# ScalarE copies a PSUM bank out ahead of the rotary step, and three chunks in four of the recurrent stage get one more FFN unit

## The chip, the cores and the metric

The kernel runs on the 8 NeuronCores of one Trainium2 chip, the same program on each, one batch element per core; the weights are the same for all. There is no exchange between cores. The metric is the device time in microseconds of the slowest core, from first to last instruction of one launch.

## The reference, cut to what matters

Input `x` has shape (8, 2048, 2048); 16 heads of 128; the FFN width is 5632 and its three weights are integers 0 to 255 with a scale per row.

```python
xn = layernorm(x)
q, k, v = xn @ Wq, xn @ Wk, xn @ Wv            # per head, 128 wide
q, k = rope(q), rope(k)                        # halves [xe*c - xo*s, xe*s + xo*c]
beta = clip(sigmoid(xn @ Wg + bg), 0.8, 0.9995)
pq, pk = elu(q) + 1, elu(k) + 1
for t in range(L):                             # per head
    S = S * beta[t] + outer(pk[t], v[t])
    z = z * beta[t] + pk[t]
    y[t] = (pq[t] @ S) / (pq[t] . z + 1e-6)
s = y @ Wo + bo
W = (wq - 128) * scale                         # for gate, up, down
ffn = (silu(xn @ Wgate.T) * (xn @ Wup.T)) @ Wdown.T
out = x + s * silu(ffn)
```

## The kernel before, in words

The program is one list of instructions per engine, written in program order; every operation names the buffers it reads and writes (`reads=`, `writes=`), and waits (semaphores) are made from these names: a writer waits for the last writer and for every reader named since. Each engine runs its own list strictly in order: PE (`pe`), DVE (`ve`), ACT (`se`), POOL (`ge`) and SP (`sp`); DMAs are issued in the same lists. So a buffer named among the reads of an operation that doesn't touch it still makes a wait.

*Stage 1* (to about 440 us) normalises x, stores it as bf16 and loads it back transposed as `xnT`, which stays on chip. Six preps of FFN weights run beside it.

*Prep* (`emit_prep`, lines L337 to L353). POOL issues a load that turns 2 MB of integers into bf16 (`raws<-wqg` or `raws<-wqu`, L340; 1.4 MB for `raws<-wqd`), DVE subtracts 128 and multiplies by the scale in place (L346, four operations, or one for `wqd`), POOL issues the store to memory (L351). There are two `raws` slots and 38 preps: 11 gate and 11 up in turn, then 16 down ("wd").

*Stage 2* (440 to about 1457 us): for each of four blocks of 512 columns the projections q, k and v, in this order; for each 16 tiles of 128 tokens. A tile is 16 matmuls into PSUM bank `m % 6` (L572; L563 for the first tile). A v tile is copied out by ACT (L582). A q or k tile goes through the rotary step and `elu + 1`:
- ACT copies the two halves of each head in swapped order into `swp` (L593, L596), from PSUM;
- DVE multiplies the PSUM bank by the cosines into `tmp` (L599); its reads name the bank and `swp`;
- POOL multiplies `swp` in place by the signed sines (L604), DVE adds it (L610), takes the minimum with 0 (L613), ACT takes `exp` (L616), DVE joins the two (L618) and scales (L625), SP stores;
- for k, POOL also makes a second output, `ob<-tmp,r_tm` (L641).

`swp`, `tmp`, `mnb` have four slots each. At the start of each projection POOL issues the 16 loads of the next projection's weights (L386).

*Stage 3* (1457 to about 3727 us): for each of 4 groups of 4 heads a loop over 16 chunks of 128 tokens, with the recurrence in chunk form, and with FFN units in between. An FFN unit (`emit_ffn(1)`) is 16 gate matmuls into bank 6 (L714), `silu` on ACT (`gsb`, L719), 16 up matmuls into bank 7 (L722), their product `gub` and its store. The product of an odd-numbered unit is one DVE operation that reads bank 7 (L735); of an even one ACT copies bank 7 out (`upsb`, L728) and POOL multiplies (L731). There are 176 units, 8 to a span of weights, which SP loads transposed (`wgT` L685, `wuT` L693) a span ahead.

One turn of the loop, `c`: in even turns one prep; loads of `vch` and `hch` from ACT's queue; `phase_A(c)`, four small matmuls into bank 0 (even) or 6 (odd, L781) and their mask on DVE (`Am`, L787); a unit; then `phase_rest` of chunk `c - 1`: numerator matmuls (L803, L808), a unit, denominator (L817, L821), `dsb` on DVE (L826), a transpose (L832), `rrow` on ACT (L835), four matmuls that spread it (L838), `ytb` on DVE (L846), a unit, the state matmuls (L853, L858), the state update on DVE (L866, L869, L873, L876) and its bf16 copy `st_b` on ACT (L880). After the loop `phase_rest` of the last chunk follows. At the start of each group SP loads `qTg` and `kTg`, which first wait for the last reader of the group before. What is left of the units comes after the four groups; here the 176 are used up in chunk 10 of the last group.

```python
for c in range(NC):
    ...
    phase_A(c)
    emit_ffn(1)
    if c > 0:
        phase_rest(g, c - 1)
phase_rest(g, NC - 1)
```

A barrier ends stages 2 and 3. *Stage 4* (3727 us to the end) multiplies by Wo and Wdown and writes the output; the change leaves it as it is.

Of the kernel before, what the change touches and what calls it, by code (L numbers as in the profile page):

```python
# [6 lines left out]
F32 = mybir.dt.float32  # L7
BF16 = mybir.dt.bfloat16
I32 = mybir.dt.int32
AF = mybir.ActivationFunctionType  # L10
# [182 lines left out]
def build_program(cfg: Cfg):  # L193
# [36 lines left out]
    with contextlib.ExitStack() as st:  # L230
        P = Prog(nc, st)

        def sb(name, shape, dt, stack=st, **kw):
            if cfg.flat:
                stack = st
            return stack.enter_context(nc.sbuf_tensor(name, shape, dt, **kw))
# [13 lines left out]
        pb = [st.enter_context(nc.psum_tensor(f"pb{i}", [128, 512], F32)) for i in range(8)]  # L250
        pbB = P.bufs("pb", 8)

        constsB = P.buf("consts")
# [31 lines left out]
        for h in range(16):  # L285
# [5 lines left out]
             reads=[selB], writes=[selB])  # L291
        for hl in range(4):
# [3 lines left out]
                 writes=[selB])  # L296
        P.op("ve", lambda e: e.tensor_scalar(out=sel4[:], in0=sel4[:], scalar1=0.0,
                                             scalar2=None, op0=ALU.is_equal),
             reads=[selB], writes=[selB])
# [83 lines left out]
        def load_wslot_group(w_h, nb, sl):  # L383
            for j in range(2):
# [9 lines left out]
              writes=[wgbB], sem="dwg")  # L394
# [8 lines left out]
        with contextlib.ExitStack() as s1:  # L403
# [6 lines left out]
            for m in range(MT):  # L410
# [4 lines left out]
                      writes=[xbB], sem=f"dx{sl}")  # L415
                P.op("ve", lambda e, xb=xb, stt=stt: e.reduce_sum(stt[:, 0:1], xb[:], axis=AX.X),
                     reads=[xbB], writes=[sttB])
                P.op("se", lambda e, xb=xb, xn=xn, stt=stt: e.activation(
                    xn[:], xb[:], AF.Square, accum_out=stt[:, 1:2]),
                    reads=[xbB], writes=[xnB, sttB])  # L420
# [3 lines left out]
                     reads=[sttB], writes=[sttB])  # L424
                P.op("ve", lambda e, stt=stt: e.tensor_tensor(stt[:, 3:4], stt[:, 2:3], stt[:, 2:3],
                                                              ALU.mult),
                     reads=[sttB], writes=[sttB])
# [3 lines left out]
                     reads=[sttB], writes=[sttB])  # L431
# [3 lines left out]
                     reads=[sttB], writes=[sttB])  # L435
                P.op("se", lambda e, stt=stt: e.activation(stt[:, 5:6], stt[:, 4:5], AF.Sqrt),
                     reads=[sttB], writes=[sttB])
                P.op("ve", lambda e, stt=stt: e.reciprocal(stt[:, 6:7], stt[:, 5:6]),
                     reads=[sttB], writes=[sttB])
# [3 lines left out]
                    reads=[xbB, sttB], writes=[xnB])  # L443
# [3 lines left out]
                if (m + 1) * 128 == (hh + 1) * LH:  # L447
# [6 lines left out]
                        writes=[xnTB[hh]], sem=f"dxnt{hh}")  # L454
        P.barrier()

        with contextlib.ExitStack() as s2:
# [53 lines left out]
            def emit_beta_tail(hh2):  # L511
                CPH2 = NC // NBH
                c0 = hh2 * CPH2
                alast = aT[:].rearrange("h (c j) -> h c j", j=C)[:, c0:c0 + CPH2, C - 1]
                for h in range(H):
                    P.mm_group([(lambda e, h=h, alast=alast, CPH2=CPH2: e.matmul(
                        pb[2][0:128, (h % 4) * CPH2:(h % 4) * CPH2 + CPH2],
                        selt[0:H, h * 128:(h + 1) * 128], alast,
                        start=True, stop=True))],
                        reads=[selB, aTB], writes=[pbB[2]])  # L520
                    P.op("ve", lambda e, h=h, c0=c0, CPH2=CPH2: e.tensor_copy(
                        aC_all[:].rearrange("p (c h2) -> p c h2", h2=H)[:, c0:c0 + CPH2, h],
                        pb[2][0:128, (h % 4) * CPH2:(h % 4) * CPH2 + CPH2]),
                        reads=[pbB[2]] + [beta_cB[c] for c in range(c0, c0 + CPH2)],
                        writes=[beta_cB[c] for c in range(c0, c0 + CPH2)])
                for c in range(c0, c0 + CPH2):
                    P.op("ve", lambda e, c=c: e.tensor_tensor(r_tm[:, c * H:(c + 1) * H],
                                                              ainv_tm[:, c * H:(c + 1) * H],
                                                              aC_all[:, c * H:(c + 1) * H],
                                                              ALU.mult),  # L530
                         reads=[beta_cB[c]], writes=[beta_cB[c]])

            emit_beta_half(0)
            for c0 in range(NC // NBH):
                emit_beta_chunk(c0)
            emit_beta_tail(0)
            swp = [sb(f"swp{i}", [128, 512], F32, stack=s2) for i in range(4)]
            tmp1 = [sb(f"tmp1{i}", [128, 512], F32, stack=s2) for i in range(4)]
            mnb_ = [sb(f"mnb{i}", [128, 512], F32, stack=s2) for i in range(4)]
# [8 lines left out]
            for nb, pname, w_h in projseq:  # L548
# [5 lines left out]
                    for m in range(MT):  # L554
# [26 lines left out]
                        if pname == "v":  # L581
# [5 lines left out]
                                reads=[obB], writes=[v_spB[m][nb]], sem=f"dvs{m % 2}")  # L587
                            continue
                        pp = m % 4
                        swp_, t1_, mn_ = swp[pp], tmp1[pp], mnb_[pp]  # L590
                        pq4 = pb[pbank][:, 0:512].rearrange("p (h x j) -> p h x j", h=4, x=2)
                        s4 = swp_[:].rearrange("p (h x j) -> p h x j", h=4, x=2)
                        P.op("se", lambda e, pq4=pq4, s4=s4: e.activation(s4[:, :, 0, :],  # L593
                                                                         pq4[:, :, 1, :], AF.Copy),
                             reads=[pbB[pbank]], writes=[swpB[pp]])
                        P.op("se", lambda e, pq4=pq4, s4=s4: e.activation(s4[:, :, 1, :],  # L596
                                                                         pq4[:, :, 0, :], AF.Copy),
                             reads=[pbB[pbank]], writes=[swpB[pp]])
                        P.op("ve", lambda e, pq4=pq4, m=m, t1_=t1_: e.tensor_tensor(  # L599
                            t1_[:].rearrange("p (h x j) -> p h x j", h=4, x=2), pq4,  # L600
                            cosb[:, m * 64:(m + 1) * 64][:, None, None, :]
                            .broadcast_to([128, 4, 2, 64]), ALU.mult),
                            reads=[pbB[pbank], swpB[pp], constsB], writes=[tmp1B[pp]])
                        P.op("ge", lambda e, m=m, swp_=swp_: e.tensor_tensor(  # L604
                            swp_[:].rearrange("p (h j) -> p h j", h=4),
                            swp_[:].rearrange("p (h j) -> p h j", h=4),
# [47 lines left out]
        with contextlib.ExitStack() as s3:  # L654
# [103 lines left out]
            for g in range(NG):  # L758
# [34 lines left out]
                def phase_rest(g, c):  # L793
# [21 lines left out]
                    for hl in range(HG):  # L815
# [65 lines left out]
                        st_b[:, g * HG * 129:(g + 1) * HG * 129],  # L881
                        st_f[:, g * HG * 129:(g + 1) * HG * 129], AF.Copy),
                        reads=[stfB], writes=[stbB])

                for c in range(NC):
                    sl = c % 2
# [238 lines left out]
```

How the kernel before makes its waits and increments, by code:

```python
        def thunk(engine, waits=waits, fn=fn, semh=semh, n_inc=n_inc):  # L114
            for sh, v in waits:
                engine.wait_ge(sh, v)
            fn(engine).then_inc(semh, n_inc)
# [10 lines left out]
        def thunk(engine, waits=waits, fns=tuple(fns), semh=semh):  # L128
            for sh, v in waits:
                engine.wait_ge(sh, v)
            last = None
            for f in fns:
                last = f(engine)
            last.then_inc(semh, 1)
# [14 lines left out]
        def thunk(engine, waits=waits, fns=tuple(fns), semh=semh):  # L149
            for sh, v in waits:
                engine.wait_ge(sh, v)
            for f in fns:
                f(engine).then_inc(semh, 16)
# [13 lines left out]
                def thunk(engine, pend=tuple(pend)):  # L167
                    for sh, v in pend:
                        engine.wait_ge(sh, v)
# [6 lines left out]
        def thunk(engine, semh=semh, v=v):  # L176
            engine.wait_ge(semh, v)
```

## Time and profile before

| | us |
|---|---|
| timed runs, two | 5173.09 and 5088.71, median 5130.9 |
| the profiled execution's own time | 5053.77 |
| its span, slowest core (core 5) | 5052.2 (cores 4985.4 to 5052.2) |
| stage 2 in it, 440 to 1457 | 1017 |
| stage 3 in it, 1457 to 3727 | 2270 |
| PE, DVE, ACT, POOL busy, of the span | 3303.8 (65%), 991.3 (20%), 528.0 (10%), 640.3 (13%) |

Busy time counts the instructions of an engine and not its waits; PE's is that of pipelined matmuls. What a stage costs is read from what the engines wait for in it, so the rows below are waits, timelines of single tiles and chunks, and the chain of work that ended last, followed back from the end. In the row of a timeline the number in brackets is the time that the engine stood idle ahead of the instruction, and what ended it.

### The profile page before, as it was taken

What the parts mean: (1) busy time and instruction counts of PE and PEld (TensorE: products, weight loads), DVE (VectorE), ACT (ScalarE), POOL (GpSimd) and SP (SyncE); (2) the same over time, 40 slices, a digit from 0 to 9 for tenths busy, and PEclk for the clock granted to TensorE, in tenths of its full rate; (3) what the DMA queues carried; (4) which work ended last, traced back from release to release, by engine and by line L of the source; (5) the groups of instructions that cost most, each with busy time, mean ns of one, the idle gap of its engine ahead of it and who ended that gap; (6) DMA issues with size and microseconds to landing.
All of it is one profiled execution on the core that took longest, in us unless ns stands there. A gap on an engine that the chain in (4) does not pass through costs nothing.

```text
span 5052.2 us, 44308 instructions; the slowest of 8 cores (4985.4 to 5052.2 us)
## 1 busy us (share of the span) xinstructions
PE 3303.8 (65%) x15056; PEld 1492.1 (30%) x15056; DVE 991.3 (20%) x1702; ACT 528.0 (10%) x1021; POOL 640.3 (13%) x721
## 2 busy tenths in 40 slices
PE   0003777868643777767886788868834888638888
PEld 0001332323221333323333333323421333213333
DVE  1233435353511111111111111111110000000000
ACT  0110122222210111101110111101100000000000
POOL 0101243333410000000000000000010000200000
PEclk9997899999877888888998888878957999869999
DMA  7761132323258354364435333254067444673443
GB/s 152 162 165 35 37 78 46 74 48 71 50 115 174 89 119 95 85 135 96 101 84 119 92 89 84 78 117 97 30 100 133 119 128 122 125 135 107 122 126 93
DMA packets 698814, 508.59 MB, mean 101 GB/s; under 512 B 428000, under 2 KB 630752, under 8 KB 692448
## 3 DMA queue, kind: packets, MB, share of 16 engines
q0 software_dynamic: 69360, 181.49, 16.9%
q1 hardware_dynamic: 459760, 162.73, 15.5%
q10 hardware_dynamic: 169472, 161.52, 11.8%
q8 instruction: 125, 2.05, 0.2%
q14 instruction: 97, 0.79, 0.1%
HBM read 337.83 MB, written 176.16 MB: 102 GB/s over the span
## 4 chain that ended last, share of the span: by engine, by line
PE 46%; DMA 17%; DVE 11%; SPq 8%; POOL 7%; issue 6%; ACT 3%; ACTq 1%; DVEq 1%; POOLq 0%
PE pb L714 11%; PE pb L722 11%; PE pb L1038 10%; SPq L984 5%; PE pb L963 5%; PE pb L572 4%; DMA raws<-wqg 4%; DMA raws<-wqu 3%; DMA raws<-wqd 3%; POOL swp L604 3%; DMA yTm<-yt_sp 2%; DMA xb<-x 2%; PE pb L838 2%; DVE tmp L618 2%; DVE tmp L610 2%
## 5 line engine op out<-in xcount | busy, mean ns | idle before, releaser
L714 PE MATMUL pb<-xnT,wgT 128*128 128x512 bf16 x2816 | 774.1, 438 | 140.1 <-DVE Am L787 107.8
L722 PE MATMUL pb<-xnT,wuT 128*128 128x512 bf16 x2816 | 690.7, 402 | 217.0 <-DVE gub L735 199.1
L572 PE MATMUL pb<-ws,xnT 128*128 128x512 bf16 x2880 | 662.7, 391 | 115.4 <-DVE tmp L599 115.3
L1038 PE MATMUL pb<-wdT,guTm 128*128 128x512 bf16 x2464 | 534.1, 379 | 0.0
L722 PEld LDWEIGHTS pb<-xnT,wuT 128*128 128x128 bf16 x2816 | 286.7, 102 | 596.3 <-issue 300.9
L714 PEld LDWEIGHTS pb<-xnT,wgT 128*128 128x128 bf16 x2816 | 299.0, 110 | 547.8 <-issue 331.5
L572 PEld LDWEIGHTS pb<-ws,xnT 128*128 128x128 bf16 x2880 | 284.1, 100 | 492.3 <-issue 185.6
L963 PE MATMUL pb<-wos,yTm 128*128 128x512 bf16 x960 | 272.3, 454 | 165.2 <-DMA yTm<-yt_sp 165.2
L1038 PEld LDWEIGHTS pb<-wdT,guTm 128*128 128x128 bf16 x2464 | 241.1, 98 | 290.7
L731 POOL TENSOR_TENSOR gub<-upsb,gsb 128x512 bf16<-128x512 bf16 x88 | 101.1, 1149 | 1507.8 <-ACT upsb L728 1507.8
L469 PE MATMUL pb<-xnT,wgb 128*16 128x512 bf16 x64 | 19.4, 470 | 409.4 <-DMA xnT<-xn_sp 395.0
L1051 POOL TENSOR_TENSOR gtl<-gtl,xtl 128x512 f32<-128x512 f32 x64 | 81.3, 1271 | 1171.8 <-DVE gtl L1048 729.8
L719 ACT ACTIVATE gsb<-pb 128x512 bf16<-128x512 f32 x176 | 105.1, 597 | 1174.5 <-PE pb L714 779.6
L604 POOL TENSOR_TENSOR swp<-swp,ssgn 128x512 f32<-128x512 f32 x128 | 162.5, 1269 | 373.6 <-DVE tmp L599 373.6
L735 DVE SCALAR_TENSOR_TENSOR gub<-pb,gsb 128x512 bf16<-128x512 f32 x88 | 60.6, 688 | 736.2 <-PE pb L821 487.7
L963 PEld LDWEIGHTS pb<-wos,yTm 128*128 128x128 bf16 x960 | 106.4, 113 | 331.2 <-issue 259.6
L1048 DVE TENSOR_TENSOR gtl<-gtl,stl 128x512 f32<-128x512 f32 x64 | 46.0, 721 | 760.6 <-ACT gtl L1045 514.4
L1028 PE MATMUL pb<-wdT,guTm 128*128 128x512 bf16 x352 | 95.9, 440 | 140.1 <-DMA wdT<-wd_sp 139.5
L1045 ACT ACTIVATE gtl<-pb 128x512 f32<-128x512 f32 x64 | 38.2, 597 | 1275.9 <-DMA guTm<-gu_sp 481.1
L616 ACT ACTIVATE mnb<-mnb 128x512 f32<-128x512 f32 x128 | 80.5, 629 | 590.4 <-DVE mnb L613 590.4
L838 PE MATMUL pb<-rrow,sel 4*128 4x128 f32 x512 | 94.1, 337 | 70.9 <-ACT rrow L835 70.9
L969 DVE TENSOR_TENSOR s_out<-pb,boW 128x512 f32<-128x512 f32 x64 | 44.3, 692 | 465.0 <-PE pb L963 386.0
(107 smaller groups left out, 2114.4 us busy)
## 6 DMA issues: line engine op xcount, KB each, us to landing
guTm<-gu_sp ACTq DMA_DIRECT2D x64, 704.0 KB, 9.8
raws<-wqg POOLq DMA_DIRECT2D x11, 2048.0 KB, 19.4
wg_sp<-raws POOLq DMA_DIRECT2D x11, 2048.0 KB, 7.7
raws<-wqu POOLq DMA_DIRECT2D x11, 2048.0 KB, 15.4
wu_sp<-raws POOLq DMA_DIRECT2D x11, 2048.0 KB, 9.3
gu_sp<-gub ACTq DMA_DIRECT2D x176, 128.0 KB, 2.0
raws<-wqd POOLq DMA_DIRECT2D x16, 1408.0 KB, 11.9
wd_sp<-raws POOLq DMA_DIRECT2D x16, 1408.0 KB, 5.5
```

The lines of the kernel that those rows point to most:

```text
L572: P.mm_group([(lambda e, k=k, m=m, sl=sl, pbank=pbank: e.matmul(pb[pbank][:, 0:512], xnT[:, k * L + m * 128:k * L + (m + 1) * 128], wslot[ ...
L604: P.op("ge", lambda e, m=m, swp_=swp_: e.tensor_tensor(swp_[:].rearrange("p (h j) -> p h j", h=4), swp_[:].rearrange("p (h j) -> p h j", h=4),
L610: P.op("ve", lambda e, t1_=t1_, swp_=swp_: e.tensor_tensor(t1_[:], t1_[:], swp_[:], ALU.add), reads=[tmp1B[pp], swpB[pp]], writes=[tmp1B[pp]])
L618: P.op("ve", lambda e, t1_=t1_, mn_=mn_: e.scalar_tensor_tensor(out=t1_[:], in0=t1_[:], scalar=0.0, in1=mn_[:], op0=ALU.max, op1=ALU.add), ...
L714: P.mm_group([(lambda e, k=k, t=t, tb=tb, sl=sl: e.matmul(pb[6][:, 0:512], wgT[sl][:, k * FS + t * 128:k * FS + (t + 1) * 128], xnT[:, k * ...
L719: P.op("se", lambda e, ii=ii: e.activation(gsb[ii][:], pb[6][:, 0:512], AF.Silu), reads=[pbB[6]], writes=[gsbB[ii]])
L722: P.mm_group([(lambda e, k=k, t=t, tb=tb, sl=sl: e.matmul(pb[7][:, 0:512], wuT[sl][:, k * FS + t * 128:k * FS + (t + 1) * 128], xnT[:, k * ...
L731: P.op("ge", lambda e, ii=ii: e.tensor_tensor(gub[ii][:], upsb[ii][:], gsb[ii][:], ALU.mult), reads=[upsbB[ii], gsbB[ii]], writes=[gubB[ii]])
L838: P.mm_group([(lambda e, hl=hl, rrow_=rrow_: e.matmul(pb[4][:, hl * 128:(hl + 1) * 128], sel4[0:HG, hl * 128:(hl + 1) * 128], rrow_[:], st ...
L963: P.mm_group([(lambda e, k=k, msl=msl, sl=sl, pbank=pbank: e.matmul(pb[pbank][:, 0:512], yTm[msl][:, k * 128:(k + 1) * 128], woslot[sl][:, ...
L984: (lambda e, kh=kh, n2=n2, j=j: e.dma_start(wdT[j][:, kh * DDS:(kh + 1) * DDS], wd_sp[n2 * DDS:(n2 + 1) * DDS, kh * 128:(kh + 1) * 128], t ...
L1038: e.matmul(pb[pbank][:, 0:DDS], guTm[msl][:, kh * 256 + mi * 128:kh * 256 + (mi + 1) * 128], wdT[j][:, kh * DDS:(kh + 1) * DDS], start=(kh ...
```

## The change

Part 1, stage 2: for a q or k tile ACT first copies the whole PSUM bank to a new SBUF buffer `qf` (two slots of 128x512 f32). The two swap copies and DVE's cosine multiply read `qf` in place of the bank. The multiply no longer names `swp` among its reads.

Part 2, stage 3: `phase_rest(g, c)` emits one more FFN unit at its end where `c % 4` is not 3, so a group hands out 60 units instead of 48, as long as there are any.

```diff
--- before.py
+++ after.py
@@ -534,6 +534,8 @@
             for c0 in range(NC // NBH):
                 emit_beta_chunk(c0)
             emit_beta_tail(0)
+            qf = [sb(f"qf{i}", [128, 512], F32, stack=s2) for i in range(2)]
+            qfB = P.bufs("qf", 2)
             swp = [sb(f"swp{i}", [128, 512], F32, stack=s2) for i in range(4)]
             tmp1 = [sb(f"tmp1{i}", [128, 512], F32, stack=s2) for i in range(4)]
             mnb_ = [sb(f"mnb{i}", [128, 512], F32, stack=s2) for i in range(4)]
@@ -587,20 +589,24 @@
                                 reads=[obB], writes=[v_spB[m][nb]], sem=f"dvs{m % 2}")
                             continue
                         pp = m % 4
-                        swp_, t1_, mn_ = swp[pp], tmp1[pp], mnb_[pp]
-                        pq4 = pb[pbank][:, 0:512].rearrange("p (h x j) -> p h x j", h=4, x=2)
+                        qp = m % 2
+                        qf_, swp_, t1_, mn_ = qf[qp], swp[pp], tmp1[pp], mnb_[pp]
+                        P.op("se", lambda e, pbank=pbank, qf_=qf_: e.activation(
+                            qf_[:], pb[pbank][:, 0:512], AF.Copy),
+                            reads=[pbB[pbank]], writes=[qfB[qp]])
+                        pq4 = qf_[:].rearrange("p (h x j) -> p h x j", h=4, x=2)
                         s4 = swp_[:].rearrange("p (h x j) -> p h x j", h=4, x=2)
                         P.op("se", lambda e, pq4=pq4, s4=s4: e.activation(s4[:, :, 0, :],
                                                                          pq4[:, :, 1, :], AF.Copy),
-                             reads=[pbB[pbank]], writes=[swpB[pp]])
+                             reads=[qfB[qp]], writes=[swpB[pp]])
                         P.op("se", lambda e, pq4=pq4, s4=s4: e.activation(s4[:, :, 1, :],
                                                                          pq4[:, :, 0, :], AF.Copy),
-                             reads=[pbB[pbank]], writes=[swpB[pp]])
+                             reads=[qfB[qp]], writes=[swpB[pp]])
                         P.op("ve", lambda e, pq4=pq4, m=m, t1_=t1_: e.tensor_tensor(
                             t1_[:].rearrange("p (h x j) -> p h x j", h=4, x=2), pq4,
                             cosb[:, m * 64:(m + 1) * 64][:, None, None, :]
                             .broadcast_to([128, 4, 2, 64]), ALU.mult),
-                            reads=[pbB[pbank], swpB[pp], constsB], writes=[tmp1B[pp]])
+                            reads=[qfB[qp], constsB], writes=[tmp1B[pp]])
                         P.op("ge", lambda e, m=m, swp_=swp_: e.tensor_tensor(
                             swp_[:].rearrange("p (h j) -> p h j", h=4),
                             swp_[:].rearrange("p (h j) -> p h j", h=4),
@@ -881,6 +887,8 @@
                         st_b[:, g * HG * 129:(g + 1) * HG * 129],
                         st_f[:, g * HG * 129:(g + 1) * HG * 129], AF.Copy),
                         reads=[stfB], writes=[stbB])
+                    if c % 4 != 3:
+                        emit_ffn(1)
 
                 for c in range(NC):
                     sl = c % 2
```

The lines move down by 6 in stage 2 behind the copy and in stage 3, and by 8 behind it. The lists of instructions show three places. Numbers behind a name are its slot or bank.

ACT, the first two q tiles of stage 2, before and then now (L593, L596 are L599, L602; L616 is L622):

```order
L593 ACTIVATE swp0<-pb0 128x4x64
L596 ACTIVATE swp0<-pb0 128x4x64
L616 ACTIVATE mnb0<-mnb0 128x512
L593 ACTIVATE swp1<-pb1 128x4x64
L596 ACTIVATE swp1<-pb1 128x4x64
L616 ACTIVATE mnb1<-mnb1 128x512
```

```order
L594 ACTIVATE qf0<-pb0 128x512
L599 ACTIVATE swp0<-qf0 128x4x64
L602 ACTIVATE swp0<-qf0 128x4x64
L622 ACTIVATE mnb0<-mnb0 128x512
L594 ACTIVATE qf1<-pb1 128x512
L599 ACTIVATE swp1<-qf1 128x4x64
L602 ACTIVATE swp1<-qf1 128x4x64
L622 ACTIVATE mnb1<-mnb1 128x512
```

Each tile has one instruction more on ACT, it stands behind the `exp` of the tile before, and it alone reads the bank.

DVE, group 0, from the end of `phase_rest(0)` to `dsb` of chunk 1 (L346 is the prep of turn 2; L866 to L876 are L872 to L882, L787 is L793, L735 is L741, L826 is L832), before and then now:

```order
L866 TENSOR_TENSOR st_f<-st_f,aC_all 128x4x128
L869 TENSOR_TENSOR st_f<-st_f,pb5 128x4x128
L873 TENSOR_TENSOR st_f<-st_f,aC_all 128x4
L876 TENSOR_TENSOR st_f<-st_f,pb2 128x4
L346 TENSOR_SCALAR raws1<-raws1,su_sb 128x2048 x4
L787 TENSOR_TENSOR Am0<-pb0,maskf 128x512
L735 SCALAR_TENSOR_TENSOR gub0<-pb7,gsb0 128x512
L826 TENSOR_SCALAR dsb1<-pb2 128x4
```

```order
L872 TENSOR_TENSOR st_f<-st_f,aC_all 128x4x128
L875 TENSOR_TENSOR st_f<-st_f,pb5 128x4x128
L879 TENSOR_TENSOR st_f<-st_f,aC_all 128x4
L882 TENSOR_TENSOR st_f<-st_f,pb2 128x4
L741 SCALAR_TENSOR_TENSOR gub0<-pb7,gsb0 128x512
L346 TENSOR_SCALAR raws1<-raws1,su_sb 128x2048 x4
L793 TENSOR_TENSOR Am0<-pb0,maskf 128x512
L741 SCALAR_TENSOR_TENSOR gub0<-pb7,gsb0 128x512
L832 TENSOR_SCALAR dsb1<-pb2 128x4
```

The added unit is the fifth, an odd one, and its product on DVE stands ahead of the prep; behind the prep stand, as before, `Am`, one product and `dsb`. That product was of the unit right behind the prep; it is now of the second unit behind it, and the one between them ends on ACT and POOL.

POOL, the last preps (wd) of the program, from turn 0 of the last group, before and then now (L731 is L737):

```order
L340 DMA raws1<-wqd 128x5632
L351 DMA wd_sp<-raws1 128x5632
L731 TENSOR_TENSOR gub1<-upsb1,gsb1 128x512 x2
L340 DMA raws0<-wqd 128x5632
L351 DMA wd_sp<-raws0 128x5632
L731 TENSOR_TENSOR gub1<-upsb1,gsb1 128x512 x3
L340 DMA raws1<-wqd 128x5632
```

```order
L737 TENSOR_TENSOR gub1<-upsb1,gsb1 128x512 x3
L340 DMA raws1<-wqd 128x5632
L351 DMA wd_sp<-raws1 128x5632
L340 DMA raws0<-wqd 128x5632
L351 DMA wd_sp<-raws0 128x5632
L340 DMA raws1<-wqd 128x5632
L351 DMA wd_sp<-raws1 128x5632
```

Products stood between a prep's store and the next prep's load; in the last group there are none now.

## Rows read from the trace of the kernel before

**Rows 1.** Windows: stage 3 (columns: length, busy us and count per engine, PEclk, DMA share, GB/s)

```profile
1457.00:3727.00 2270.00, 1617.05 (x8000) 769.37 (x8000) 369.26 (x682) 247.00 (x458) 142.28 (x152) 0.83 0.44 100
```

**Rows 2.** Waits: us in total, times, longest us

```profile
POOL swp L604 <- DVE tmp L599: 373.6, 62, 57.7
...
PE pb L714 <- DVE Am L787: 107.8, 30, 18.9
```

**Rows 3.** Timeline, one q tile (columns: start us, us, engine, line, operation, count, idle before)

```profile
753.82 0.63 ACT L616 ACTIVATE mnb<-mnb 128x512 f32<-128x512 f32 x1 [4.35 <-DVE mnb L613]
...
754.81 0.38 ACT L596 ACTIVATE swp<-pb 128x256 f32<-128x256 f32 x1
...
756.02 0.68 DVE L599 TENSOR_TENSOR tmp<-pb,cosb 128x512 f32<-128x512 f32 x1
756.85 1.26 POOL L604 TENSOR_TENSOR swp<-swp,ssgn 128x512 f32<-128x512 f32 x1 [4.46 <-DVE tmp L599]
...
759.53 0.63 ACT L616 ACTIVATE mnb<-mnb 128x512 f32<-128x512 f32 x1 [4.34 <-DVE mnb L613]
```

**Rows 4.** Timeline, one k tile

```profile
635.45 0.63 ACT L616 ACTIVATE mnb<-mnb 128x512 f32<-128x512 f32 x1 [4.46 <-DVE mnb L613]
...
637.04 0.69 DVE L625 TENSOR_TENSOR ob<-tmp,ainv_tm 128x512 bf16<-128x512 f32 x1 [0.17 <-DVE tmp L618]
637.14 1.50 POOL L641 TENSOR_TENSOR ob<-tmp,r_tm 128x512 bf16<-128x512 f32 x1 [3.11 <-DVE tmp L618]
...
638.60 1.26 POOL L604 TENSOR_TENSOR swp<-swp,ssgn 128x512 f32<-128x512 f32 x1
...
641.27 0.63 ACT L616 ACTIVATE mnb<-mnb 128x512 f32<-128x512 f32 x1 [4.45 <-DVE mnb L613]
```

**Rows 5.** Timeline, POOL at the change from q to k

```profile
832.43 8.53 POOL L386 DMA_DIRECT2D ws<-wv  x16
```

**Rows 6.** Groups by line: ACT's copy from PSUM in the v projection

```profile
L582 ACT ACTIVATE ob<-pb 128x512 bf16<-128x512 f32 x64 | 38.0, 596 | 136.9 <-PE pb L572 69.8 <-DMA v_sp<-ob 47.4 <-DMA kh_sp<-ob 19.5
```

**Rows 7.** Timeline of stage 3, from a prep's load to the following chunk

```profile
2937.90 1.15 POOL L731 TENSOR_TENSOR gub<-upsb,gsb 128x512 bf16<-128x512 bf16 x1 [19.82 <-ACT upsb L728]
2938.01 1.06 DVE L873 TENSOR_TENSOR st_f<-st_f,aC_all 128x4 f32<-128x4 f32 x1
...
2951.12 1.69 DVE L346 TENSOR_SCALAR raws<-raws,sd_sb 128x5632 bf16<-128x5632 bf16 x1 [11.71 <-DMA raws<-wqd]
...
2954.15 6.27 PE L722 MATMUL pb<-xnT,wuT 128*128 128x512 bf16 x16 [5.91 <-DVE gub L735]
...
2977.17 0.17 DVE L873 TENSOR_TENSOR st_f<-st_f,aC_all 128x4 f32<-128x4 f32 x1
```

**Rows 8.** Chain that ended last, stage 3: start us, us, what

```profile
1624.61 15.31 DMA raws<-wqu
...
2071.63 16.27 DMA raws<-wqu
...
2798.52 12.86 DMA raws<-wqd
...
3211.92 11.02 DMA raws<-wqd
...
3575.18 0.22 PE pb L853 x4
...
3575.73 3.45 PE pb L714 x16
...
3633.12 0.22 PE pb L853 x4
...
3681.88 0.64 ACT st_b L880
...
3726.46 0.64 ACT st_b L880
```

**Rows 9.** Timeline, SP: the gate weights' 16 transposing loads of one span

```profile
2933.51 26.45 SPq L685 DMA_TRANSPOSE wgT<-wg_sp  x16
```

## The prediction

> **What bounds the kernel now.** I went from the stage windows to the waits, then to the timeline of one tile or one chunk, and last to the chain that ended last. No engine is full. In stage 3 PE is busy 1617 of 2270 us at a granted clock of 0.83 [rows 1], and what it lacks is waits on short hand-overs.
>
> Stage 2, q tiles: successive `exp`s (L616) start 5.72 us apart (753.82, 759.53). POOL's sign multiply L604 starts at 756.85, although the second swap copy (L596) ends at 755.19; it starts 0.15 after the end of DVE's L599 (756.02 + 0.68) [rows 3], and the waits name L599 62 times, 373.6 us [rows 2]. The reason is in the code: L599 lists the swap buffer among its reads although it doesn't read it, so L604, which overwrites that buffer, waits for it. k tiles: 5.83 us apart, and there L604 starts when POOL's own L641 ends (637.14 + 1.50) [rows 4]. So a q tile is set by ACT, DVE, POOL, DVE in turn, a k tile by POOL's two operations in that chain. PE needs 3.45 us for a tile's 16 matmuls [rows 8] and waits.
>
> Stage 3: every second chunk begins with a preparation ("prep"): POOL issues a load, and DVE, in order, stands until it lands. In one such pair POOL's `gub` ends at 2939.05 and the load follows; DVE's L346 starts at 2951.12 after 11.71 idle; PE works on to 2948.24 and stands 5.91 us, since L722 needs bank 7, which DVE has not read [rows 7]. On the chain, six pairs with 2 MB loads take 2071.63 - 1624.61 = 447.0 us, 74.5 each; six with wd loads 3211.92 - 2798.52 = 413.4, 68.9 each; a pair with no prep 3633.12 - 3575.18 = 57.9 [rows 8]. A prep thus costs 16.6 us (2 MB) or 11 us (wd). Near the end, chunks without FFN units: five take 3726.46 - 3681.88 = 44.6, 8.9 each [rows 8].
>
> **Part 1, the copy to `qf`.** ACT gains 128 copies of 0.596 us (L582 has the same source and size [rows 6]); it is idle over half of each tile, but they lie between `exp` and the swaps, on the chain. For q: the swaps end 1.37 after `exp` starts [rows 3]; the copy puts 0.6 and a hand-over of 0.1 ahead of them, and 0.2 leads to POOL, so L604 could start at about 2.3 instead of 3.03. That alone gives -0.72 a tile.
>
> But L599 now has two SBUF inputs (`qf` and `cosb`) where it had one and a PSUM bank. What that does beside POOL is shown twice. DVE's L873 (two SBUF inputs, 128x4) takes 0.17 us alone and 1.06 when it starts during POOL's L731, ending with it at 2939.07 [rows 7]. And L641, started 0.10 after L625 (two SBUF inputs), ends 0.91 after L625 does [rows 4]: its 1.50 seems to hold a wait. So I take it that the second of two such operations stands until the first is done. In q, L599 still starts 2.20 after `exp` (behind L625 on DVE) and ends at 2.88; L604 stands from 2.3 to then and needs 0.9 more: it ends at 3.80 instead of 4.29. Gain 0.49 a tile. The Trainium skill ("SBUF — State Buffer", Who interferes with whom) says so: a DVE instruction with two SBUF inputs and a GpSimd instruction that reads SBUF exclude each other for the whole instruction. Trace and rule agree, by the 1.06 us. By it alone the sum is as here.
>
> In k, DVE's L625 and L599 follow each other just when POOL wants L641 and L604. If POOL comes in between, L599 ends at 3.87 instead of 2.88, L604 at 4.80 instead of 4.41: +0.39. If L599 goes first, L641 ends at 3.87 and L604 at 5.09: +0.68. I take +0.5, near the middle, as nothing shows which goes first.
>
> Counts: the first tile of each q projection is set by POOL issuing the next weights (8.53 us [rows 5]), so 15 + 15 + 15 + 10 = 55 q tiles: -27. 64 k tiles: +32. A PSUM bank comes free when the copy ends (about 1.15 after `exp`) instead of L599 (2.88); PE waits for that only at the head of each v projection, 1.7 x 4 = -7. Part 1: -2 us; bounds -47 (no exclusion: 55 x 0.72, and the 7) to +37 (k +0.68, q nothing).
>
> **Part 2, one more FFN unit in three chunks of four.** There are 176 units. At three a chunk they last to chunk 10 of the last group; now group 2 uses the last, and all of group 3 (plus two chunks) runs bare. A unit costs PE two halves of 3.45, 6.9 us, wherever it stands [rows 8], so nothing is gained by moving it but cover.
>
> *Preps with cover.* Odd-numbered units end on DVE, even ones on ACT and POOL. Before, six units a pair: the unit ahead of a prep was always even, its POOL multiply ahead of the load. Now 5, 13, 35 or 43 units of the group are out at chunks 2, 4, 10, 12: the extra unit ahead of the prep is odd, so POOL issues the load one unit earlier in PE's work, and the next unit frees bank 7 through ACT, not DVE. PE's work after the load grows from 9.2 us by 6.9 (the extra unit), 3.45 (the up half that was blocked) and 0.4 to 20.0. What it must outlast for wd: 12.1 from `gub` to L346, 1.7 multiply [rows 7], then POOL's store issue, a `gub` of 1.15, ACT's DMA and `gsb`, DVE's `gub`: 18. Covered, so those 6 pairs lose their 11 us: -66. With 2 MB, the loads of [rows 8] take 15.3 and 16.3 us, and four multiplies do what one does here: about 24, so 4 to 5 us stay: 6 x -12 = -72. What is late next there is that backlog behind POOL's store. Bounds: 0 (DVE still blocks) and -166 (all gone).
>
> *Preps without.* At chunks 6, 8, 14 the count is even: as before, less the state matmuls, now ahead of the unit: 9 x 0.7 = +6. At chunk 0 the wait for `kTg` hides the prep, before and now.
>
> *Group 3.* No `gub` stands between the loads on POOL any more, so each load is issued when the prep before it is done, a pair (18 us) ahead: three of 11 us shrink to their 2 us of DVE: -27.
>
> *`Am`.* In odd chunks PE's next gate waits 3.2 us for `Am` behind DVE's state update (107.8 us, 30 times [rows 2]). In 12 of them a unit now stands between the two, leaving about 1.2: -24.
>
> *The bare tail.* A chunk with three units costs (57.9 - 41.4) / 2 = 8.25 beyond the units, a bare one 8.9: 12 more, +8. At the last group change the unit that covered 7 us of the wait for `kTg` is gone: +7. Queues: SP's span loads (the gate's 16 take 26.45 us [rows 9], the up's as many follow) come once in 8 units, every 75 to 80 us instead of 92 to 99, so they stay covered; the `vch` loads on ACT's queue keep their place at the chunk's start.
>
> Part 2: -138 + 6 - 27 - 24 + 15 = -168.
>
> **Sum.** 5053.8 (the profiled execution) - 2 - 168 = 4884. The two timed runs lie 35 and 119 us above it (median 5130.9), so I say 4900. Changes under about 2% (100 us) can't be told from none here.
>
> **Rivals.**
> 1. The DVE and POOL exclusion does not touch L599 (its small inputs differ from L873's): part 1 -47, total 4839. For: no row shows L599 with two SBUF inputs. Against: the 1.06 us row.
> 2. The stalls move but stay: after the extra unit PE meets the same blocked DVE, for instance because `gub`, `gsb` and `dsb` queue up behind POOL's store. Then -138 is 0, and 5054 - 2 - 30 = 5022, no difference. For: all four engines are in order, and one blocked store holds ACT too. Against: the 20 us against 18 above.
> 3. k tiles lose the full 0.68 and q gains nothing (L604 comes first and L599 stands behind it): part 1 +37, total 4923.
> 4. Slower: denser span transposes lengthen the prep loads. Each extra us costs about 21 us (9 + 12 pairs), so from about 8 us more per load all is lost; at 13 more (29 us) it is 5053.8 - 170 + 273 = 5157. For: load and transposes share the 16 DMA engines, and the loads of [rows 8] already differ. Against: those engines are 0.44 busy in this stage [rows 1].
>
> That the added calls do nothing is excluded by the order: the units are there.
>
> **How the numbers follow.** My forecast 60%; rival 1, 11%; rival 2, 18%; rival 3, 7%; rival 4, 4%. The range, 4800 to 5015: below, rival 1 with another 45 from pairs fully covered; above, most of rival 2 and the timed runs' offset. Faster by over 2%: nine tenths of my forecast, rivals 1 and most of 3, 0.73; within 2%: rival 2 and the rest, 0.22; slower 0.05.
>
> **What would show it.** q tiles about 5.2 us and k tiles about 6.3 us apart; L604 longer than 1.27 in q, or L599 far over 0.69 in k. The waits of DVE's L346 on wd loads shrunk in group 3 to nothing; pairs without a stall of L722 at chunks 2, 4, 10, 12; 16 bare chunks of some 9 us ahead of the barrier. I am wrong if q tiles fall to 5.0 with k at 5.83, if pairs at chunks 4 and 12 still show PE standing 6 us, or if a bare chunk takes over 12 us.

## The result and the profile after

The changed kernel takes 4969.4 us (median of 11 runs, 4916.5 to 5280.3) against 5130.9 (median of 10). The ratio is 0.9715, with a 95% interval of 0.9677 to 0.9754, so about 144 us of 5054 are gone. Executions in which the cores of one die were granted a lower clock are left out of the ratio; a little of the same shows in stage 4 of the profiled one, which the change doesn't touch, where cores 0 and 1 took 1358 and 1373 us at a clock of 0.81 to 0.82 and the others 1300 to 1317 at 0.83 to 0.85. The forecast was 4900, with a range of 4800 to 5015. The profiled execution took 4951.1 us, its slowest core 4949.6.

In the rows below the cosine multiply is L605 (was L599), POOL's sign multiply L610 (L604), DVE's scaling L631 (L625), k's POOL scaling L647 (L641), the gate and up matmuls L720 and L728 (L714, L722), the A matmuls L787 (L781). L340, L346 and L351, the load, the scaling and the store of a preparation, keep their numbers.

First the windows of the slowest core, stage 3 and then stage 4, which answer to [rows 1]:

```profile
1450.20:3577.00 2126.80, 1555.19 (x8000) 768.92 (x8000) 368.37 (x682) 247.00 (x457) 142.45 (x153) 0.83 0.47 106
3577.00:4949.60 1372.60, 957.13 (x3840) 400.88 (x3840) 89.42 (x128) 38.23 (x64) 115.88 (x130) 0.81 0.52 119
```

Stage 3 was 2270 us long and is 2127. What follows compares stages 2 and 3 on all eight cores, and not the spans of whole executions. Stage 2 is counted from ACT's first copy of a tile to the first preparation's load behind it, stage 3 from there to the load of `boW`:

| us, mean of 8 cores (lowest to highest) | before | after |
|---|---|---|
| stage 2 | 1006.5 (1002.3 to 1008.2) | 1006.3 (1004.1 to 1014.5) |
| stage 3 | 2254.3 (2231.7 to 2273.8) | 2119.5 (2093.5 to 2146.2) |

So the gain of 135 us lies in stage 3, and part 1 comes to nothing, as forecast (-2). The waits of the slowest core answer to [rows 2]; two more rows from before come first:

```profile
PE pb L722 <- DVE gub L735: 199.1, 24, 14.4
...
PE pb L781 <- DMA kTg<-kt_sp: 134.1, 4, 57.2
```

and now:

```profile
POOL swp L610 <- ACT swp L602: 328.5, 61, 56.5
...
PE pb L787 <- DMA kTg<-kt_sp: 173.8, 4, 57.5
...
PE pb L728 <- DVE gub L741: 78.6, 9, 14.6
...
PE pb L720 <- DVE Am L793: 63.8, 24, 20.0
```

POOL's sign multiply no longer waits for DVE but for the swap copies. PE's stall of the up matmuls on `gub` has gone from 199.1 us in 24 waits to 78.6 in 9, the one for `Am` from 107.8 in 30 to 63.8 in 24. The wait for `kTg` has grown from 134.1 to 173.8.

**A q tile and a k tile.** The timeline of a q tile, which answers to [rows 3]:

```profile
812.58 0.63 ACT L622 ACTIVATE mnb<-mnb 128x512 f32<-128x512 f32 x1 [3.24 <-DVE mnb L619]
...
814.35 0.42 ACT L602 ACTIVATE swp<-qf 128x256 f32<-128x256 f32 x1
814.78 0.69 DVE L605 TENSOR_TENSOR tmp<-qf,cosb 128x512 f32<-128x512 f32 x1
814.91 1.68 POOL L610 TENSOR_TENSOR swp<-swp,ssgn 128x512 f32<-128x512 f32 x1 [3.75 <-ACT swp L602]
...
818.01 0.63 ACT L622 ACTIVATE mnb<-mnb 128x512 f32<-128x512 f32 x1 [3.25 <-DVE mnb L619]
```

L605 starts 2.20 after `exp`, as forecast. L610 starts 0.13 after it and takes 1.68 instead of 1.26: it ends at 816.59, 4.01 after `exp`, and the tiles are 5.43 apart (before 5.72). And a k tile, which answers to [rows 4]:

```profile
833.21 0.63 ACT L622 ACTIVATE mnb<-mnb 128x512 f32<-128x512 f32 x1 [7.58 <-DVE mnb L619]
...
834.84 1.56 POOL L647 TENSOR_TENSOR ob<-tmp,r_tm 128x512 bf16<-128x512 f32 x1 [3.05 <-DVE tmp L624]
...
835.42 1.53 DVE L605 TENSOR_TENSOR tmp<-qf,cosb 128x512 f32<-128x512 f32 x1
...
836.36 1.71 POOL L610 TENSOR_TENSOR swp<-swp,ssgn 128x512 f32<-128x512 f32 x1
...
839.49 0.63 ACT L622 ACTIVATE mnb<-mnb 128x512 f32<-128x512 f32 x1 [4.09 <-DVE mnb L619]
```

POOL's L647 comes first. L605 starts during it, stands until it is done (1.53 instead of 0.69), and the next, L610, stands in its turn for L605. Tiles are 6.28 apart (before 5.83).

**A preparation with cover, and one without.** The first is that of chunk 2 of group 2 (chunks counted from 0), the second that of chunk 6; both answer to [rows 7]:

```profile
2881.35 1.15 POOL L737 TENSOR_TENSOR gub<-upsb,gsb 128x512 bf16<-128x512 bf16 x1 [18.25 <-ACT upsb L734]
...
2882.44 0.59 POOL L340 DMA_DIRECT2D raws<-wqd  x1
...
2891.08 3.62 PE L728 MATMUL pb<-xnT,wuT 128*128 128x512 bf16 x16
...
2893.16 1.69 DVE L346 TENSOR_SCALAR raws<-raws,sd_sb 128x5632 bf16<-128x5632 bf16 x1 [4.66 <-DMA raws<-wqd]
...
2898.44 3.62 PE L728 MATMUL pb<-xnT,wuT 128*128 128x512 bf16 x16
...
3021.67 0.59 POOL L340 DMA_DIRECT2D raws<-wqd  x1
...
3033.40 1.69 DVE L346 TENSOR_SCALAR raws<-raws,sd_sb 128x5632 bf16<-128x5632 bf16 x1 [18.07 <-DMA raws<-wqd]
...
3036.43 6.35 PE L728 MATMUL pb<-xnT,wuT 128*128 128x512 bf16 x16 [5.84 <-DVE gub L741]
```

At chunk 2 PE runs through both up groups without a wait, while DVE stands 4.66 us at L346. At chunk 6 DVE stands 18.07 us and PE 5.84 behind it, and the matmuls after the stall take 6.35 instead of 3.62.

The same over all of stage 3, from the timelines of all cores: a chunk is counted from its first A matmul to the next chunk's, and from each length 6.9 us are taken for every FFN unit in it, so that before and after can be set side by side (mean of 8 cores):

| chunk, group 2, us without its units | 2 | 3 | 4 | 5 | 6 | 7 | 8 | 9 | 10 | 11 | 12 | 13 | 14 |
|---|---|---|---|---|---|---|---|---|---|---|---|---|---|
| before | 16.9 | 9.8 | 15.8 | 10.2 | 15.1 | 9.7 | 15.4 | 9.9 | 16.8 | 9.5 | 15.4 | 9.1 | 16.5 |
| after | 5.6 | 7.2 | 6.2 | 10.5 | 16.8 | 9.7 | 16.8 | 10.2 | 6.7 | 8.8 | 5.1 | 10.3 | 16.0 |

Before, each of these chunks has three units; after, four, but three in chunks 4, 8 and 12. Chunks 2, 4, 10 and 12 get 10 us shorter each; 6, 8 and 14 stay as long as they were.

### The profile page after: what moved, and what is told of

It is laid out like the page before. It is cut to its first block, busy times and chain, and to the rows that moved or that the text cites. A ratio compares the mean times of both kernels' runs of the same rounds, so it can differ in the third digit from the quotient of the medians.

```text
span 4949.6 us, 44185 instructions; the slowest of 8 cores (4842.6 to 4949.6 us)
## 1 busy us (share of the span) xinstructions
PE 3273.3 (66%) x15056; PEld 1498.8 (30%) x15056; DVE 1041.4 (21%) x1702; ACT 612.5 (12%) x1149; POOL 691.8 (14%) x721
## 4 chain that ended last, share of the span: by engine, by line
PE 47%; DMA 15%; SPq 9%; DVE 9%; POOL 7%; issue 7%; ACT 4%; ACTq 1%; DVEq 0%; POOLq 0%
PE pb L720 11%; PE pb L1046 11%; PE pb L728 11%; SPq L992 5%; PE pb L971 5%; POOL swp L610 4%; PE pb L574 4%; DMA raws<-wqu 4%; DMA raws<-wqg 3%; DMA yTm<-yt_sp 3%; PE pb L844 2%; DMA xb<-x 2%; DVE tmp L616 2%; SPq L766 1%; DMA raws<-wqd 1%
## 5 line engine op out<-in xcount | busy, mean ns | idle before, releaser
L720 PE MATMUL pb<-xnT,wgT 128*128 128x512 bf16 x2816 | 724.5, 416 | 97.2 <-DVE Am L793 63.8
L728 PE MATMUL pb<-xnT,wuT 128*128 128x512 bf16 x2816 | 656.8, 388 | 95.1 <-DVE gub L741 78.6
L1046 PE MATMUL pb<-wdT,guTm 128*128 128x512 bf16 x2464 | 571.2, 397 | 0.0
L720 PEld LDWEIGHTS pb<-xnT,wgT 128*128 128x128 bf16 x2816 | 286.0, 105 | 465.7 <-issue 222.4
L728 PEld LDWEIGHTS pb<-xnT,wuT 128*128 128x128 bf16 x2816 | 279.7, 100 | 445.1 <-issue 127.2
L737 POOL TENSOR_TENSOR gub<-upsb,gsb 128x512 bf16<-128x512 bf16 x88 | 101.3, 1151 | 1264.8 <-ACT upsb L734 1264.6
L610 POOL TENSOR_TENSOR swp<-swp,ssgn 128x512 f32<-128x512 f32 x128 | 214.1, 1673 | 328.5 <-ACT swp L602 328.5
L741 DVE SCALAR_TENSOR_TENSOR gub<-pb,gsb 128x512 bf16<-128x512 f32 x88 | 60.7, 690 | 621.0 <-PE pb L827 235.1
L1036 PE MATMUL pb<-wdT,guTm 128*128 128x512 bf16 x352 | 93.0, 430 | 140.3 <-DMA wdT<-wd_sp 139.7
L605 DVE TENSOR_TENSOR tmp<-qf,cosb 128x512 f32<-128x512 f32 x128 | 139.5, 1090 | 140.1 <-ACT qf L594 140.1
L844 PE MATMUL pb<-rrow,sel 4*128 4x128 f32 x512 | 106.6, 370 | 62.8 <-ACT rrow L841 62.8
## 6 DMA issues: line engine op xcount, KB each, us to landing
raws<-wqg POOLq DMA_DIRECT2D x11, 2048.0 KB, 19.2
raws<-wqu POOLq DMA_DIRECT2D x11, 2048.0 KB, 16.2
raws<-wqd POOLq DMA_DIRECT2D x16, 1408.0 KB, 11.9
```

Source lines behind the costliest of these rows:

```text
L610: P.op("ge", lambda e, m=m, swp_=swp_: e.tensor_tensor(swp_[:].rearrange("p (h j) -> p h j", h=4), swp_[:].rearrange("p (h j) -> p h j", h=4),
L720: P.mm_group([(lambda e, k=k, t=t, tb=tb, sl=sl: e.matmul(pb[6][:, 0:512], wgT[sl][:, k * FS + t * 128:k * FS + (t + 1) * 128], xnT[:, k * ...
L728: P.mm_group([(lambda e, k=k, t=t, tb=tb, sl=sl: e.matmul(pb[7][:, 0:512], wuT[sl][:, k * FS + t * 128:k * FS + (t + 1) * 128], xnT[:, k * ...
L737: P.op("ge", lambda e, ii=ii: e.tensor_tensor(gub[ii][:], upsb[ii][:], gsb[ii][:], ALU.mult), reads=[upsbB[ii], gsbB[ii]], writes=[gubB[ii]])
L844: P.mm_group([(lambda e, hl=hl, rrow_=rrow_: e.matmul(pb[4][:, hl * 128:(hl + 1) * 128], sel4[0:HG, hl * 128:(hl + 1) * 128], rrow_[:], st ...
L1046: e.matmul(pb[pbank][:, 0:DDS], guTm[msl][:, kh * 256 + mi * 128:kh * 256 + (mi + 1) * 128], wdT[j][:, kh * DDS:(kh + 1) * DDS], start=(kh ...
```

## The experiments

Theory A: a preparation is covered if the FFN unit ahead of its load ends on DVE. Then POOL, which runs its operations in order, issues the load a unit earlier, and the next unit frees bank 7 through ACT, not through the blocked DVE. The extra units only change the count, odd or even, at four of seven chunks. The theory has two halves, the earlier load and the bank freed by ACT; no run takes them apart. Rival theory B: it is the extra PE work between load and stall that covers. For part 1: the longer POOL and DVE operations come from two SBUF inputs on DVE, or, as rival, from the copies and swaps on ACT.

**1. Each part by itself.** `p1_only` leaves the added call out:

```diff
-                    if c % 4 != 3:
-                        emit_ffn(1)
```

> The changed kernel without the added emit_ffn: stage 2 as changed, stage 3 as before. Theory (part 1 is two opposite terms that cancel): stage 2 lasted 1006.5 us on the mean of the cores before and 1006.3 after, with q tiles 5.43 and k tiles 6.28 us apart; so a ratio of 1.00 to the kernel before, within 0.5%, and stage 3 at about 2254. Rival (part 1 gives something that stage 2 does not show, such as an earlier start of stage 3): 20 to 50 us, ratio 0.990 to 0.996.

`p2_only` adds this call to the kernel before, and nothing else.

> The kernel before with the added emit_ffn alone. Theory (part 2 carries the whole gain, the parts are independent): ratio about 0.972, stage 3 at about 2120 us as after, q tiles 5.72 and k tiles 5.83 apart. Rival (the two parts help each other): a smaller gain, ratio 0.980 or more.

`p1_only` comes to a ratio of 1.0036 (0.9953 to 1.0119), with stage 2 at 1003.7 (mean of 8 cores). Its stage 3, 2254 expected, is 2266.5 (2231.6 to 2329.7): six cores lie at 2232 to 2269, as before, and cores 2 and 3 at 2314 and 2330, for which no cause was looked for. `p2_only` has q tiles 5.72 and k tiles 5.83 apart, stage 2 at 1007.5 and stage 3 at 2123.6 (2090.9 to 2158.8), against 2119.5 for both parts; no ratio is given for it, and the stage is what counts here. One row of the waits of each, first `p1_only`, where the 24 stalls are back:

```profile
PE pb L728 <- DVE gub L741: 246.1, 24, 17.8
```

and `p2_only`, where only 9 are left:

```profile
PE pb L722 <- DVE gub L735: 77.8, 9, 13.0
```

Part 2 carries the whole gain; part 1 costs and gives the same.

**2. Only the turns.** `turns_swapped` is the kernel before with one comparison changed, and no unit moved:

```diff
-                    if cur["ffn"] % 2 == 0:
+                    if cur["ffn"] % 2 == 1:
```

> The kernel before with one comparison changed: odd-numbered units now end on ACT and POOL, even ones on DVE; no unit is moved. So the unit ahead of every preparation ends on DVE, POOL issues the load one unit earlier, and the next unit frees bank 7 through ACT. Theory A (which engine the unit ahead of the load ends on is what covers it, the extra unit only turned that round at 4 of 7 places): the stall of the up matmuls on gub goes at all 24 preparations inside groups, 10 of 2 MB at about 9.8 us and 14 of wd at about 10.4 us as measured in the changed kernel, so 5054 - 244 = about 4810, ratio 0.95. Theory B (the 6.9 us of extra PE work between preparation and blocked wait is what covers it): PE meets the blocked DVE a little later, at the transpose after the den matmuls, and loses there what it won; 5054 within 40, ratio 0.99 to 1.01.

Stage 3 takes 2005.3 us (1966.4 to 2026.5), 249 less than before, and its slowest core is faster there than the fastest of the changed kernel. On core 4, stage 3 in the windows, then the waits of DVE for wd loads:

```profile
1448.10:3459.50 2011.40, 1535.00 (x8000) 744.27 (x8000) 368.57 (x682) 247.10 (x457) 142.42 (x153) 0.87 0.52 112
```

```profile
DVE raws L346 <- DMA raws<-wqd: 0.3, 1, 0.3
```

The waits have no row at all of L722 for `gub`. One preparation in the timeline (chunk 2 of group 2):

```profile
2625.52 0.59 POOL L340 DMA_DIRECT2D raws<-wqd  x1
...
2640.90 1.69 DVE L346 TENSOR_SCALAR raws<-raws,sd_sb 128x5632 bf16<-128x5632 bf16 x1
...
2641.79 3.62 PE L722 MATMUL pb<-xnT,wuT 128*128 128x512 bf16 x16
```

The load is out 15.4 us before DVE comes to L346, which starts without a wait. Theory A is confirmed and B falls: with not one unit added, all 24 stalls are gone, those of the 2 MB loads too. Swapping one comparison is worth 249 us in this stage, the change under study 135.

That 249 meets the expected 244 is in part luck. By the chunk lengths, taken as above, the 24 preparations gave 296 us: 15.4 each with 2 MB, where 9.8 were expected because the changed kernel had won so much, and 10.1 each with wd. Of these, 28 us were lost again at the group changes and 16 in the odd chunks. The whole kernel took 4886.9 us in the profiled execution, where about 4810 were expected; cores 0 and 1 took 1419 and 1403 us in stage 4, which the edit doesn't touch, and the others 1301 to 1328.

**3. The same units, other turns.** For these runs all transposing loads were replaced by plain loads of the same blocks, here for `wgT` (`xnT`, `wuT`, `qTg`, `kTg` and `wdT` alike), so that they multiply other numbers; they are compared with each other alone.

```diff
-                        wgT[sl][:, k * FS:(k + 1) * FS],
-                        wg_sp[s * FS:(s + 1) * FS, k * 128:(k + 1) * 128], transpose=True))
+                        wgT[sl][:, k * FS:(k + 1) * FS].rearrange("p (a d) -> p a d", d=128),
+                        wg_sp[s * FS:(s + 1) * FS, k * 128:(k + 1) * 128].rearrange("(a p) d -> p a d", p=128)))
```

`plain_after` is the changed kernel in this form:

> The changed kernel with every transposing load (xnT, wgT, wuT, qTg, kTg, wdT) replaced by a plain load of the same 128x128 blocks, untransposed: the products are of other numbers, the work of PE, ACT, DVE and POOL is the same. It is the base for the three runs beside it, and no time of it is set against the kernel before. Expected of stage 3 by the theory that the pairs are set by units and preparations alone: the up matmuls stand for gub at chunks 6, 8 and 14 of groups 0 to 2 (5 to 13 us each), and nowhere else; the wait for kTg is another, as plain loads take another time. If the transposes had a share in which pairs are covered, stalls would show at chunks 2, 4, 10 and 12 too, or none at all.

`plain_swapped` adds the swapped comparison of experiment 2:

> As plain_after, with the units' turns swapped. Theory A (what counts is the engine that the unit ahead of the load ends on): the pairs change places: the up matmuls stand for gub at chunks 2, 4, 10 and 12 (11 to 12 us with 2 MB, 5 to 6 with wd) and not at chunks 6, 8 and 14; 12 preparations lose their cover and 9 win it, so stage 3 is some 30 us longer than in plain_after. Theory B (what counts is the amount of PE work between): the stalls stay at chunks 6, 8 and 14 and stage 3 is the same.

`plain_turns` makes every unit ahead of a preparation end on DVE:

```diff
-            def emit_ffn(n):
+            def emit_ffn(n, dve=None):
...
-                    if cur["ffn"] % 2 == 0:
+                    on_dve = cur["turn"] % 2 == 1 if dve is None else dve
+                    cur["turn"] += 1
+                    if not on_dve:
...
-                        emit_ffn(1)
+                        emit_ffn(1, dve=True if c % 2 == 0 else None)
...
                         emit_preps_until(cur["prep"] + 1)
+                        cur["turn"] = 0
```

> As plain_after, with the extra units, and the unit ahead of every preparation made to end on DVE (turns start anew at each preparation, the extra unit ahead of one always ends on DVE). Theory A: the 9 preparations at chunks 6, 8 and 14 lose their stall as well, 9 x 10 = 90 us of stage 3 against plain_after, and it stands 0 to 20 us from plain_best, since the extra units give nothing themselves. Rival (the extra units are worth something by themselves): stage 3 more than 20 us shorter than plain_best's.

The wait of the up matmuls for `gub` on core 4, first `plain_after`:

```profile
PE pb L728 <- DVE gub L741: 78.4, 9, 13.2
```

then `plain_swapped`:

```profile
PE pb L728 <- DVE gub L741: 106.5, 12, 14.1
```

In `plain_turns` there is no such row. By chunk, the stalls of `plain_after` stand at 6, 8 and 14 of groups 0 to 2 (11.1 to 12.7 us with 2 MB loads, 5.5 to 6.2 with wd) and nowhere else behind the first chunk; in `plain_swapped` at 2, 4, 10 and 12 (11.4 to 13.8, 5.6 to 6.9) and nowhere else. Stage 3 is 2088.9 in `plain_after`, 2135.3 in `plain_swapped` (46 more; 30 expected), 1982.1 in `plain_turns` (107 less; 90 expected). The pairs change places with the turns, as theory A has it.

**4. Both parts done otherwise.** `plain_best` has no extra unit, the swapped comparison, and a cosine multiply that reads the bank again:

```diff
+                        pq4 = pb[pbank][:, 0:512].rearrange("p (h x j) -> p h x j", h=4, x=2)
                         P.op("ve", lambda e, pq4=pq4, m=m, t1_=t1_: e.tensor_tensor(
...
-                            reads=[qfB[qp], constsB], writes=[tmp1B[pp]])
+                            reads=[pbB[pbank], qfB[qp], constsB], writes=[tmp1B[pp]])
```

> Plain loads as in plain_after. Stage 3: no extra unit, the units' turns swapped as in turns_swapped: about 90 to 115 us shorter than plain_after's. Stage 2: qf as in the changed kernel, but the cosine multiply reads the PSUM bank, once the copy is done; the swaps still read qf. Theory on stage 2 (a DVE instruction with two SBUF inputs and a POOL instruction stand for each other): POOL's sign multiply falls from 1.67 to 1.27 us on the mean, the multiply from 1.09 to 0.69, q tiles from 5.43 to about 4.96 apart, k tiles from 6.28 to about 5.83; stage 2 shorter than plain_after's by 55 x 0.47 + 64 x 0.45 = 55, less 7 for the bank that comes free later. Rival (the longer times come from the copy and from swaps that read SBUF on ACT): q 5.43, k 6.28, stage 2 the same.

Stage 2 takes 960.3 us (959.5 to 960.8) against 1004.4 in `plain_after`: 44 less, 48 expected. The sign multiply in `plain_after` and the two groups of instructions in `plain_best` (core 4, mean duration in ns behind the busy time), and one q tile of `plain_best`:

```profile
L610 POOL TENSOR_TENSOR swp<-swp,ssgn 128x512 f32<-128x512 f32 x128 | 214.2, 1674 | 328.6 <-ACT swp L602 328.6
```

```profile
L611 POOL TENSOR_TENSOR swp<-swp,ssgn 128x512 f32<-128x512 f32 x128 | 163.6, 1278 | 329.3 <-ACT swp L602 329.3
L606 DVE TENSOR_TENSOR tmp<-pb,cosb 128x512 f32<-128x512 f32 x128 | 87.5, 684 | 146.0 <-ACT qf L594 146.0
```

```profile
745.04 0.68 DVE L606 TENSOR_TENSOR tmp<-pb,cosb 128x512 f32<-128x512 f32 x1
745.17 1.27 POOL L611 TENSOR_TENSOR swp<-swp,ssgn 128x512 f32<-128x512 f32 x1 [3.75 <-ACT swp L602]
```

The sign multiply still starts 0.13 after the cosine multiply, beside it, but takes 1.27 and not 1.67; q tiles are 5.02 apart, k tiles 5.83. The copies and the swaps from SBUF are all still there, so the rival falls: it was the second SBUF input on DVE. Stage 3 is 1984.3, against 1982.1 in `plain_turns`: units moved forward are worth nothing once the preparations are covered.

That the gains of `turns_swapped` and of this stage 2 add up in a kernel with its transposing loads is not shown; as an estimate from these stages, 5054 - 249 - 46 (1006.5 - 960.3) would be about 4760.

## Why the prediction was right

**Part 1** (-2 forecast, -0.2 measured; -2.8 in `p1_only`). Its mechanism stood: DVE's multiply and POOL's operations exclude each other, q tiles gain and k tiles lose. That the sum fits so closely is luck, as its two large terms were both too large: from the first to the last `exp` (in v, the first to the last copy), all q projections together are 18 us shorter (27 forecast), the k projections 26 longer (32 forecast), the v projections 6 shorter (7 forecast; means of 8 cores). As to a q tile, 5.23 was forecast and 5.43 came. The step that failed is "needs 0.9 more": that was read off L641 behind L625, another operation. L610 needs 1.12 more after L605 ends (816.59 - 815.47), nearly the whole of its 1.27, so a q tile gains 0.29 and not 0.49. In k the forecast held: +0.45, by the order "POOL comes in between", with L610 ending 4.86 after `exp` (4.80 forecast). The Trainium skill ("SBUF — State Buffer", Who interferes with whom) has it that such a pair excludes each other for the whole instruction; the 1.67 us against 1.27 in experiment 4 agree.

One reading ahead of it was too quick: that L599 lists the swap buffer "although it doesn't read it". That read put L599 behind the swaps, which read the same bank. The Trainium skill ("PSUM — Partial Sum Buffer", PSUM bank collisions raise a hardware error) says that two engines may not use one bank in the same partitions at once; no run here shows it, and none has that read merely dropped. The multiply of experiment 4 reads the bank when the only ACT copy of it is done.

**Part 2** (-168 forecast, -135 measured), term by term, from the chunk lengths less 6.9 us a unit, mean of 8 cores (the rest of the distance from the sum's 4884 to the profiled 4951 isn't the change's: the slowest core took 1373 us in stage 4, 50 more than the slowest before):

| term | forecast | measured |
|---|---|---|
| 6 covered preparations with wd | -66 | -63 |
| 6 covered with 2 MB | -72 | -59 |
| 9 without cover | +6 | +6 |
| group 3: preparations and bare chunks | -19 | -31 |
| `Am`, odd chunks 3 to 13 | -24 | -6 |
| group changes (chunks 15) | +7 | +19 |

*Cover.* Right by its mechanism, and at the chunks that the forecast named. About 5 us of a 2 MB load stay (chunk 2 takes 38.4 with 2 MB, 33.2 with wd), as forecast; the price from which they were taken was too high, because 16.6 us came from the chain of the slowest core, and over all cores such a chunk is only some 14 us longer than one with no preparation.

*`Am`.* The wait shrank as forecast: in the twelve chunks behind an added unit (3, 7, 11 and 15) PE's gate waits 1.46 or 0.95 us for `Am` instead of 3.24. PE's idle time in the odd chunks 3 to 15, without the wait for `kTg` that ends chunk 15, fell by 6 to 8.5 us a group, 23 in all. What failed is taking PE's idle time for time won: chunks 3 and 11 got 10 us shorter over the three groups, chunk 7 not at all. In chunk 7 (mean of the groups) the idle time fell from 5.1 to 3.7 us, while the granted clock fell from 0.94 to 0.91: behind the den matmuls of that chunk a unit now ends on POOL, ACT's `rrow` stands for it, and the gate matmuls that follow take 6.33 instead of 3.62 (group 1, slowest core):

```profile
2493.79 6.33 PE L720 MATMUL pb<-xnT,wgT 128*128 128x512 bf16 x16
```

In chunks 15 what was won is lost again in the wait for `kTg`, which ends that chunk.

*Group changes.* The step that failed is that SP's queue and the prep at chunk 0 cost nothing. From PE's last use of `qTg` to the next group's first A matmul it took 37.6, 37.0 and 36.3 us before (means of 8 cores) and takes 54.7, 38.9 and 46.4. At the first change SP was still issuing up transposes when `qTg` came free, 9.9 us late on the mean, since span loads come closer together. At the last one, on core 5 (the row of a DMA queue shows how long SP was at issuing the four):

```profile
3381.39 52.54 SPq L766 DMA_TRANSPOSE qTg<-qt_sp  x4
...
3390.09 0.54 POOL L351 DMA_DIRECT2D wd_sp<-raws  x1 [15.98 <-DVE raws L346]
3390.62 0.54 POOL L340 DMA_DIRECT2D raws<-wqd  x1
3434.03 12.91 SPq L772 DMA_TRANSPOSE kTg<-kt_sp  x4
```

The prefetched loads, a gain in group 3's own chunks, run beside the `qTg` transposes. Where a preparation's load is issued 12 to 16 us behind the start of these four, they take 10.5 to 11.5 us (means over 8 cores); where it is issued within 4 us of their start, as in `turns_swapped`, 23 to 38; with one load 8 us ahead of it and one 9 us behind, as here and in `p2_only`, 30 and 33. That the loads are the cause is read from this coincidence: over all 15 group changes of the five kernels with transposing loads no core takes over 14 us in the first case, and none under 16 in the others. It was not tried by itself. And the loss is half as large as it looks: at the last change `qTg` takes 20 us more than before, but the `kTg` transposes that follow are done in 15.8 us from the first issue to the last landing, instead of 25.3, so PE starts only 10 us later.

**The rivals.** Rival 1 (no exclusion) asked for q tiles at 5.0, and they are at 5.43. Rival 2 (stalls move but stay): 15 of 24 are gone, and their chunks are some 10 us shorter each. Rival 3 fits neither tile: k loses 0.45, q gains 0.29. Rival 4 (denser transposes lengthen the loads) isn't seen; 2 MB loads of `wqu` land in 16.2 us (median; 15.4 before), those of `wqg` in 19.2 (19.4), wd loads in 11.9 as before:

```profile
raws<-wqu POOLq DMA_DIRECT2D x11, 2048.0 KB, 16.2
...
raws<-wqd POOLq DMA_DIRECT2D x16, 1408.0 KB, 11.9
```

## What to carry to other kernels

When an engine that runs in order must wait for a transfer, look for what stands ahead of that transfer's issue on the issuing engine's queue, and who empties the bank that the next work needs: which of two engines takes a turn decided 249 us here, and moving work to cover the wait got half of it by a side effect. A term "moved work covers a stall" should be tested first without moving the work. And an SBUF copy that takes a multiply off a PSUM bank can cost on DVE and POOL what it saves in waiting; count the SBUF inputs that run beside a POOL operation.

## What the runs showed of the hardware that was not expected

- A stall costs PE more than its length. After 5.84 us of standing the next 16 up matmuls take 6.35 us instead of 3.62 (chunk 6 above; 6.27 after 5.91 in [rows 7]). The granted clock of that stretch is 0.56, near the lower of its two levels (1.2 GHz):

```profile
3036.43:3042.78 6.35, 6.35 (x23) 2.41 (x24) 0.00 (x0) 0.60 (x1) 0.00 (x0) 0.56 0.61 248
```

So PE's stall of about 6 us and the slower matmuls behind it make up 8.6 of the some 10 us that such a preparation costs a chunk.
- The bare chunks of group 3 run at a granted clock of 0.50, the level of 1.2 GHz, through all of them; PE is busy 75 of 142 us there (slowest core of the changed kernel):

```profile
3433.00:3575.00 142.00, 75.10 (x592) 62.30 (x592) 57.36 (x131) 21.76 (x48) 2.67 (x5) 0.50 0.32 92
```

- Four transposing loads of `qTg` took SP between 9.3 and 52.5 us for the same bytes in the changed kernel; the long ones had a preparation's load issued within 10 us of their start.
